# Two-expert transformer layer: the second feed-forward expert on a pair of tiles, tokens moving

**Profiler page.** The page is one execution under the profiler, slowest core; times in us unless marked ns, Lnnn a source line. Parts: engine busy times, 40 slices in busy tenths (PEclk is TensorE's granted clock), DMA queues, the critical chain, the costliest instruction groups (busy, mean ns, idle before and its releaser), DMA issues. The chain is left out here.

```text
span 1035.2 us, 13311 instructions
## 1 busy us (share of the span) xinstructions
PE 918.1 (89%) x4636; PEld 628.6 (61%) x4636; DVE 524.8 (51%) x931; ACT 413.3 (40%) x808; POOL 177.3 (17%) x190
## 2 busy tenths in 40 slices
PE   6758997999999899999999889999998766989996
PEld 5647884555557533333333468888876655767774
DVE  4246556566624675888886252222223534344543
ACT  3343231445542145777777533131212413243331
POOL 2447332005221103200000014040203000000000
PEclk9979997899999766999999989999999999799998
DMA  9834378766540415443300311020022231010000
GB/s 330 301 136 143 99 229 216 172 175 154 144 103 3 130 42 160 94 97 84 79 7 2 139 45 54 1 92 0 1 92 77 71 125 42 1 41 11 21 21 31
DMA packets 90691, 97.38 MB, mean 94 GB/s; under 512 B 22888, under 2 KB 61620, under 8 KB 90612
## 3 DMA queue, kind: packets, MB, share of 16 engines
q1 hardware_dynamic: 88688, 93.74, 31.1%
q10 hardware_dynamic: 1796, 2.50, 0.7%
q0 software_dynamic: 128, 0.10, 0.0%
HBM read 70.76 MB, written 25.17 MB: 93 GB/s over the span
## 5 line engine op out<-in xcount | busy, mean ns | idle before, releaser
L1718 DVE TENSOR_REDUCE row_max<-pair 128x1 f32<-128x1024 f32 x128 | 153.5, 1221 | 42.1 <-PE pair L872 39.6
L1351 ACT ACTIVATE cprobs<-work 128x512 f32<-128x512 f32 x174 | 97.4, 598 | 39.8 <-PE work L882 38.8
L1316 ACT ACTIVATE probs<-pair 128x512 f32<-128x512 f32 (+3 forms) x128 | 49.4, 437 | 65.4 <-PE pair L783 61.8
L898 PE MATMUL acc<-cprobs,v_cross 128*32 128x512 f32 x512 | 74.3, 654 | 0.1
L882 PE MATMUL work<-q_cross,k_cross 50*128 50x512 f32 x174 | 65.8, 451 | 6.6 <-ACT cprobs L1351 5.5
L626 PE MATMUL pair<-actT_hi,ff_hi 128*128 128x512 f32 (+1 forms) x176 | 70.6, 401 | 0.0
L872 PE MATMUL pair<-k_cross,q_cross 48*128 48x512 f32 x256 | 66.3, 516 | 4.8 <-DVE row_max L1718 3.9
L627 PE MATMUL pair<-actT_lo,ff_hi 128*128 128x512 f32 (+1 forms) x176 | 70.5, 401 | 0.0
L628 PE MATMUL pair<-actT_hi,ff_lo 128*128 128x512 f32 (+1 forms) x176 | 70.2, 399 | 0.0
L872 PEld LDWEIGHTS pair<-k_cross,q_cross 48*128 48x128 f32 x256 | 26.1, 201 | 69.4 <-issue 58.3
L1957 POOL TENSOR_TENSOR ff_lo<-ff_raw,ff_hi 128x1536 fp32r<-128x1536 f32 (+3 forms) x13 | 38.3, 2950 | 152.1 <-ACT ff_hi L1198 152.1
(11 more groups left out here) (350 smaller groups left out, 2207.1 us busy)
## 6 DMA issues: line engine op xcount, KB each, us to landing
q_self<-q_scr SPq DMA_DIRECT2D x48, 128.0 KB, 3.1
k_self<-k_scr SPq DMA_DIRECT2D x48, 128.0 KB, 3.2
cv_scr<-cv_tile SPq DMA_DIRECT2D x8, 512.0 KB, 9.1
v_scr<-v_tile SPq DMA_DIRECT2D x8, 512.0 KB, 3.6
v_self<-v_scr SPq DMA_DIRECT2D x16, 256.0 KB, 3.6
k_cross<-ck_scr SPq DMA_DIRECT2D x32, 128.0 KB, 2.7
v_cross<-cv_scr SPq DMA_DIRECT2D x16, 256.0 KB, 3.6
q_cross<-cq_scr SPq DMA_DIRECT2D x32, 128.0 KB, 3.4
```

What stands on the lines that cost most here:

```text
L898: mm = pe.matmul(acc[(2 * j + h) * 32:(2 * j + h + 1) * 32, :], vs[:, block_no * 32:(block_no + 1) * 32], cross_prob(u, 2 * r + j, h), sta ...
L1316: free(act.activation(probs[:, n % 4, j, r * P:L], acc[:, r * P:L], ACT.Exp, scale=scale), ("self", "T", u, r, j))
L1351: free(act.activation(cross_prob(u, r, h), acc[:, :], ACT.Exp, scale=scale), ("cross", "T", u, r, h))
L1718: free(dve.tensor_reduce(row_max[:, u % 2, j, i:i + 1], acc[:, :, :].rearrange("p a b -> p (a b)"), AX, ALU.max, negate=True), product)
```

**Old kernel.**

| What | Value |
|---|---|
| Median of the runs | 1043.03 us |
| The profiled execution: its time, its span | 1037.32 us, 1035.2 us |
| TensorE, VectorE, ScalarE, GpSimd busy | 918.1 (89%), 524.8 (51%), 413.3 (40%), 177.3 (17%) us |
| TensorE busy, 700 to 740 us (first expert) | 20.00 of each 20 us |
| TensorE busy, 850 to 855 us (second expert) | 0.04 of 5 us |
| Granted clock, 835 to 840 us and 855 to 860 us | 0.77 and 0.72 |
| High part of a 128x1536 weight piece, ScalarE | 1478 ns |
| Low part of the same, VectorE | 1755 ns |

**Task.**

```python
# self attention and cross attention leave hidden_states: 2 batches of 512 tokens, 512 wide; I = 1376
vm = expert_mask(token_type_ids)[..., None]      # 1 for tokens of the "vision" expert
mi = rms_norm(hidden_states, ln_post_attn_w)
v_out = jax.nn.silu(mi @ v_gate) * (mi @ v_up) @ v_down
l_out = jax.nn.silu(mi @ l_gate) * (mi @ l_up) @ l_down
hidden_states = hidden_states + jnp.where(vm, v_out, l_out)
# a second block follows: attention over a projected memory, a gate, an RMS norm
```

**Modification.** The second expert gets the form of the first. Tiles 3 and 7 of the two batches are taken together: the weights are stationary, 256 tokens (two runs of 128) move, the hidden block comes out with hidden columns on the partitions, and no transposes are left. Its blocks continue the first expert's numbering, banks and semaphores; the hidden ring becomes eight slots of 256 tokens; the downs of a cut come after the second block of the next cut (those of the first expert's last cut after the first). A cut's first block waits for its gate and up pieces only, its downs for the rest. The other six tiles stand under a branch at the end of each cut, as three pairs, with buffers, semaphores and the two work banks of their own, so that no counts have to be made up where they are skipped. The load of `wm_raw`, which shares memory with `silu_t` and `hid_t`, now waits for the last two blocks.

```diff
+        ring2_hi = sb_at("ring2_hi", [P, 2 * RING, 2 * P], F32R, area_c)
+        ring2_lo = sb_at("ring2_lo", [P, 2 * RING, 2 * P], F32R, area_c + 8 * KB)
+        other_silu = sb_at("other_silu", [P, 2 * P], F32, area_b + 6 * KB)
+        other_hid = sb_at("other_hid", [P, 2 * P], F32, area_b + 7 * KB)
+        other_hi = sb_at("other_hi", [P, 3, 2 * P], F32R, area_b + 8 * KB)
+        other_lo = sb_at("other_lo", [P, 3, 2 * P], F32R, area_b + 11 * KB)
...
+        LAST = (TB - 1, T - 1)
+        OTHERS = [(i, TB + i) for i in reversed(range(TB - 1))]
+        FF_CUTS = [(0, f, b) for f in range(len(FS)) for b in range(B)] + [(1, f, 0) for f in range(len(FS))]
+        FF_BLOCKS = [(*cut, i) for cut in FF_CUTS for i in range((FS[cut[1]] + P - 1) // P)]
+        blocks_of = {cut: [q for q, at in enumerate(FF_BLOCKS) if at[0:3] == cut] for cut in FF_CUTS}
+        tiles_of = {(e, f, b): [b * TB + i for i in range(TB)] if e == 0 else list(LAST) for e, f, b in FF_CUTS}
         FF_ORDER = []
-        for q, (f, b, i) in enumerate(FF_BLOCKS):
-            FF_ORDER.append(("block", q))
-            if i == 0 and q:
-                FF_ORDER += [("down", (*FF_BLOCKS[q - 1][0:2], t)) for t in range(TB)]
-        FF_ORDER += [("down", (*FF_CUTS[-1], t)) for t in range(TB)]
-        FF_FIRST = len(FS) * T
-
-        FF_SKEW = FF_FIRST - len(FF_BLOCKS)
+        for c, cut in enumerate(FF_CUTS):
+            for q in blocks_of[cut]:
+                FF_ORDER.append(("block", q))
+                if c and q == blocks_of[cut][FF_CUTS[c - 1][0]]:
+                    FF_ORDER += [("down", (FF_CUTS[c - 1], t)) for t in tiles_of[FF_CUTS[c - 1]]]
+            if cut[0] == 1:
+                FF_ORDER.append(("others", cut[1]))
+        FF_ORDER += [("down", (FF_CUTS[-1], t)) for t in tiles_of[FF_CUTS[-1]]]
+        SECOND = blocks_of[(1, 0, 0)][0]
...
+        def ring_at(q):
+            w = block_rows(q)
+            if q < SECOND:
+                return ring_hi[0:w, q % RING, :], ring_lo[0:w, q % RING, :]
+            n = (q - SECOND + RING) % (2 * RING)
+            return ring2_hi[0:w, n, :], ring2_lo[0:w, n, :]
+
+        def ring_reader(q):
+            if q < SECOND + RING:
+                return FF_BLOCKS[q - RING][0:3] if q >= RING else None
+            return FF_BLOCKS[q - 2 * RING][0:3] if q >= SECOND + 2 * RING else FF_BLOCKS[SECOND - 1][0:3]
+
+        def pieces_at(q):
+            e, f, b, i = FF_BLOCKS[q]
+            c = ff_cuts.index((e, f)) + 1
+            if c == len(ff_cuts):
+                return []
+            number, cut = len(weight_pieces(ff_cuts[c])), ff_cuts[c]
+            if e == 0:
+                n = b * ((FS[f] + P - 1) // P) + i - 1
+                return [(cut, n)] if 0 <= n < number else []
+            return [(cut, i)] if i < 2 else [(cut, n) for n in range(2, number)]
+
+        def tokens(act_, e, k, b):
+            if e == 0:
+                return act_[:, k, b * L:(b + 1) * L]
+            return pair_tokens(act_, k, *LAST)
+
+        def pair_tokens(act_, k, t0, t1):
+            return act_[:, k, :].rearrange("p (b n) -> p b n", b=B)[:, :, t0 * P:(t0 + 1) * P]
...
             def block_product(q):
-                f, b, i = FF_BLOCKS[q]
+                e, f, b, i = FF_BLOCKS[q]
                 if i == 0 and b == 0:
-                    wait_weights(pe, (0, f))
-                if i == 0 and f == 0:
+                    wait_weights(pe, (e, f), len(weight_pieces((e, f))) - 2)
+                if i == 0 and f == 0 and e == 0:
                     for t in range(b * TB, (b + 1) * TB):
                         wait_emptied(pe, ("actT", "mlp", t))
                 product = ("block", q)
                 acc = claim(pe, product, (PR0, PR1)[q % 2])
-                s, w = cut_at[(0, f)][0], block_rows(q)
+                s, w, n = cut_at[(e, f)][0], block_rows(q), (L, 2 * P)[e]
                 for g in range(2):
+                    dst = acc[0:w, g, 0:n] if e == 0 else acc[0:w, g, 0:n].rearrange("p (b n) -> p b n", b=B)
                     for k in range(KH):
                         c0 = (2 * k + g) * FS[f] + i * P
-                        mm = three(pe, acc[0:w, g, :], both(ff_hi[s], ff_lo[s], slice(None), slice(c0, c0 + w)),
-                                   both(actT_hi, actT_lo, slice(None), k, slice(b * L, (b + 1) * L)), k == 0, k == KH - 1)
+                        mm = three(pe, dst, both(ff_hi[s], ff_lo[s], slice(None), slice(c0, c0 + w)),
+                                   (tokens(actT_hi, e, k, b), tokens(actT_lo, e, k, b)), k == 0, k == KH - 1)
                 fill_done(mm, product)
 
-            def first_down(f, b, t):
-                s, a = cut_at[(0, f)][0], KH * 2 * FS[f]
-                qs = [q for q, at in enumerate(FF_BLOCKS) if at[0:2] == (f, b)]
-                if t == 0:
+            def down(cut, t):
+                e, f, b = cut
+                s, a, qs = cut_at[(e, f)][0], KH * 2 * FS[f], blocks_of[cut]
+                at = tiles_of[cut].index(t)
+                if at == 0:
+                    wait_weights(pe, (e, f))
                     pe.wait_ge(ring_ready, qs[-1] + 1)
-                product = ("down", 0, f, b * TB + t)
-                acc = claim(pe, product, (A0, A1)[t % 2])
+                product = ("down", e, f, t)
+                acc = claim(pe, product, (A0, A1)[at % 2])
                 for i, q in enumerate(qs):
-                    w, cols = block_rows(q), slice(t * P, (t + 1) * P)
-                    mm = three(pe, acc[:, :], (ring_hi[0:w, q % RING, cols], ring_lo[0:w, q % RING, cols]),
+                    w, (hi, lo), cols = block_rows(q), ring_at(q), slice(at * P, (at + 1) * P)
+                    mm = three(pe, acc[:, :], (hi[:, cols], lo[:, cols]),
                                (ff_hi[s][0:w, a + i * H:a + (i + 1) * H], ff_lo[s][0:w, a + i * H:a + (i + 1) * H]),
                                i == 0, i == len(qs) - 1)
                 fill_done(mm, product)
 
+            def others(f):
+                s, a, nb = cut_at[(1, f)][0], KH * 2 * FS[f], (FS[f] + P - 1) // P
+                n = len(OTHERS) * (blocks_of[(1, f, 0)][0] - SECOND)
+                d = 2 * len(OTHERS) * f
+                wait_weights(pe, (1, f))
+                for place_ in (W0, W1):
+                    pe.wait_ge(bank_freed[place_], fills[place_])
+                for pair in OTHERS:
+                    for i in range(nb):
+                        w = min(P, FS[f] - i * P)
+                        if n:
+                            pe.wait_ge(others_hid_done, n)
+                        for g in range(2):
+                            dst = banks[W0][0:w, g * 2 * P:(g + 1) * 2 * P].rearrange("p (b n) -> p b n", b=B)
+                            for k in range(KH):
+                                c0 = (2 * k + g) * FS[f] + i * P
+                                mm = three(pe, dst, both(ff_hi[s], ff_lo[s], slice(None), slice(c0, c0 + w)),
+                                           (pair_tokens(actT_hi, k, *pair), pair_tokens(actT_lo, k, *pair)), k == 0, k == KH - 1)
+                        n += 1
+                        mm.then_inc(others_filled, 1)
+                    pe.wait_ge(others_ready, n)
+                    for at in range(2):
+                        if d:
+                            pe.wait_ge(others_added, d)
+                        cols = slice(at * P, (at + 1) * P)
+                        for i in range(nb):
+                            w = min(P, FS[f] - i * P)
+                            mm = three(pe, banks[W1][:, :], (other_hi[0:w, i, cols], other_lo[0:w, i, cols]),
+                                       (ff_hi[s][0:w, a + i * H:a + (i + 1) * H], ff_lo[s][0:w, a + i * H:a + (i + 1) * H]),
+                                       i == 0, i == nb - 1)
+                        d += 1
+                        mm.then_inc(others_down, 1)
+                pe.wait_ge(others_added, d)
             for what, u in FF_ORDER:
                 if what == "block":
                     block_product(u)
+                elif what == "down":
+                    down(*u)
                 else:
-                    first_down(*u)
-
-            for group in FF_GROUPS:
-                before = list(fills)
-                if len(group) == T - B:
                     with pe.If(vision[T] > 0):
-                        feed_forward(group)
-                    with pe.Else():
-                        for p_ in range(H0):
-                            pe.wait_ge(bank_filled[p_], before[p_])
-                            pe.sem_inc(bank_filled[p_], fills[p_] - before[p_])
-                else:
-                    feed_forward(group)
-                ff_fills[group] = (before, list(fills))
...
             def next_piece(nxt, i):
+                c = ff_cuts.index(nxt)
                 if i == 0:
-                    c = ff_cuts.index(nxt) - 1
                     act.wait_ge(raw_in[cut_at[nxt][0]], raw_count[nxt])
```

(210 more changed lines are left out.)

52 lines of the change are left out of this document (1 added, 51 removed).

**Predicted.** It took the second expert to be bound by TensorE's columns and, a third of the time, hand-overs. 47 us against 70.8, ring_lo covered, gave 26 us at most; less about 10, some 16: 1027 us, 8 in 10 between 1017 and 1036.

**Outcome.** New time over old: 0.9745, so faster.

The changed kernel took 1020.85 us (median of 5 runs, 1016.74 to 1035.07), the kernel before 1049.7 us (1042.86 to 1056.36) beside it. The ratio is 0.9745, 95% interval 0.9692 to 0.9798: faster. The same kernel timed again gave 1025.03 against 1044.75 us, ratio 0.9836 (0.9749 to 0.9924).

The account below looks back on a forecast made before the run.

Parts of the forecast that it names:

- The path: Second expert: some 16 us saved, all on the path, since the next stage follows directly; wm_raw load may cost a microsecond.
- The columns: Second expert on TensorE: cuts of 384 at 12.8 us each and the last at 8.5 us, 47 us against 70.8.
- The 10 us taken off: Second expert: about 10 us deducted from the 26 us for remaining branches and the ScalarE and VectorE work behind each block.
- the 26 us at most: Second expert: upper limit of the saving, 47 us of matmuls against 70.8, with 2.8 us of ring_lo covered.
- Four branches at 1.5 to 2 us each: Skipped branches of the second expert: all four stay, at 1.5 to 2 us each, against 9.9 us in three before.
- The 2.8 us of ring_lo covered: TensorE's 2.8 us wait for the first expert's last ring_lo is covered by the block put before it.
- About 4.2 us of VectorE for each block: Behind each second-expert block: low part of 1.76 us on VectorE plus the block's own steps, 4.2 us, as TensorE needs.
- The other side: Second expert: branches 5 us each, chain 3 us per cut, late wm_raw 1 us; about 1050 us; slower by over 2% 0.03.
- The size: Whole kernel: some 16 us saved in the second expert, 1027 us predicted; within 2% 0.71, faster by over 2% 0.26.

**Why the prediction was right.**

**The main cause.** The stretch from the first expert's last block to the next stage fell from 79.5 to 63.1 us, by 16.4 us, in two halves of like size. The branch that skips the six other tiles, with the semaphore counts made up behind it, cost 11.4 us in the old form (79.5 us with it, 68.1 with those tiles left out of the program) and costs 3.3 us in the new one, which makes up no counts (63.1 and 59.8 us): 8.1 us. Without any branch the old form takes 68.1 and the new one 59.8 us: 8.3 us from the form. Each half is good to some 2 us, by how differently the granted clock fell behind like waits. The form paid here only because the cuts run into one another: with the downs put right behind their own cut's blocks the stretch took 80.7 us, and the kernel's time was that of the kernel before (ratio 1.0003, 0.9951 to 1.0055).

The branch itself became no shorter. TensorE's sequencer runs ahead of its matmuls (in the changed kernel the third branch starts at 836.44 us, the last matmul ahead of it at 838.42 us) and shows the branch under its line of the kernel, first the kernel before, then the changed one (shortest, median and longest of four in ns):
```profile
L1040 PEldq COMPARE_BRANCH  x4: 438/3288/3417, 810.4 to 864.7; - x4
...
L1034 PEldq COMPARE_BRANCH  x4: 2265/3460/3714, 807.7 to 846.1; - x4
```
What went is what stood behind it. In the trace of the kernel before six raises of semaphores follow each branch, 0.15 us apart (behind the first from 813.75 to 814.65 us), there is a stop of 2.9 us among those behind the third branch (851.40 to 854.31 us), and behind the fourth TensorE waits 1.15 us for VectorE's counts. Together that is 3 x 0.9 + 2.9 + 1.15 = 6.8 us of the 8.1 us, an estimate; the new form with made-up counts was not run.

**The path.** The prediction had the whole saving on the path, since the next stage follows directly. Right: what is behind the stretch took 167.5 us before and 166.8 us after.

**The columns.** Gate and up at 0.12 us per matmul of 256 columns and downs at 0.23 us were to make 47 us. Right: in the changed kernel the former start 0.12 us apart and the latter 0.23 us. With the first expert's last downs (24 x 0.23 = 5.5 us) that is 52.5 us; the measured 63.1 us leave 10.6 us: 8.5 us of listed waits and about 2 us of low clock, for which the prediction had no term.

**The 10 us taken off.** From the 26 us at most, which counted 2.8 us of waiting for ring_lo (the low part of a hidden block) as covered, the prediction took some 10 us. The sum held, two of its terms did not: that it came out is in part luck, since branches priced too high made up for a wait and a low clock priced at nothing. (1) Four branches at 1.5 to 2 us each, 6 to 8 us: mis-sized, they cost 3.3 us. Two show as gaps, 2.9 us together; behind the first cut TensorE waits 1.8 us for weights, with the branch and without it, and behind the last no gap shows. (2) The 2.8 us of ring_lo covered by the block put ahead of the first expert's last downs: failed. TensorE waited 3.8 us for a bank (where a down product adds up) instead, and restarted at a lower clock (0.66 from 800 to 805 us); with those downs put back in front of the block the stretch took 63.2 us, the same. (3) About 4.2 us of VectorE for each block, as much as TensorE needs: right in size. In the changed kernel's VectorE timeline the products start 4.0 us apart while a low part stands behind each:
```profile
794.67 2.58 DVE L1764 TENSOR_TENSOR ring_lo<-hid_t,ring_hi 128x256 fp32r<-128x256 f32 x1 [0.54 <-ACT ring_hi L1404]
797.18 1.75 DVE L1770 TENSOR_TENSOR ff_lo<-ff_raw,ff_hi 128x1536 fp32r<-128x1536 f32 x1
798.85 1.40 DVE L1749 SCALAR_TENSOR_TENSOR hs<-acc,is_l,hs 128x512 f32<-128x512 f32 x2
...
807.55 0.42 DVE L1759 TENSOR_TENSOR hid_t<-pair,silu_t 128x256 f32<-128x256 f32 x1 [2.49 <-ACT silu_t L1398]
...
811.57 0.42 DVE L1759 TENSOR_TENSOR hid_t<-pair,silu_t 128x256 f32<-128x256 f32 x1
...
815.58 0.42 DVE L1759 TENSOR_TENSOR hid_t<-pair,silu_t 128x256 f32<-128x256 f32 x1
```
It shows on TensorE once, as 1.8 us of waiting for the second cut's weights. The first three lines are what TensorE's wait for the bank is made of: the adds that free it stand behind a ring_lo of 2.58 us and a low part of 1.75 us.

**The other side.** A slower kernel, about 1050 us, needed 5 us per branch, 3 us per cut from ScalarE and VectorE, and a late load of wm_raw. None came: the four branches cost 3.3 us together, the next cut's weights held TensorE once, for 1.8 us, and the later load held nothing: its first transpose starts 0.23 us after the last down.

**The size.** 16 us were forecast from the stretch and 16.4 us are there, 1.6% of 1043 us; 1020.85 us lies in the range. The first timed ratio, 0.9745, is 2.5%; the second, of the same kernel, 0.9836. Nothing in the traces outside the stretch answers to the difference of some 10 us: between the trace of the kernel before and the second of the changed kernel no other part differs by more than 0.7 us. What differs from one execution to the next, in a part of the program that is the same, is how long TensorE stays at half clock in cross attention: in two traces of the changed kernel the granted clock from 420 to 430 us was 0.50 and 0.94, and cross attention took 247.2 and 235.6 us. At a like mean clock the changed kernel is 17.1 us ahead (an estimate from a straight line through 24 runs, 95% from 15.6 to 18.6), which is the stretch within its error. That the clock made the rest of the first ratio is likely, but not shown: the five runs of the kernel before in that timing have no clock on record.

**What to carry to other kernels.**

A branch whose body is always skipped is not free: price it by the idle of TensorE in front of the next matmul, and keep the counts of the skipped part off the common semaphores. A form with operands ready as the next product's stationary side paid here only with another cut's work between a block and its down; the queue of every engine has to be ordered for that, and whether another order of VectorE's would take away the last waits was not tried. Judge a change of 1 to 2% by the stretch that it touches and by the traces at a like clock, when executions of one program spread by as much.

**What the runs showed of the hardware.**

TensorE's sequencer spent 2.27 to 3.71 us on each branch over a skipped block in the changed kernel; the gap between matmuls was 1.27 and 1.62 us at two of them, with no semaphores to make up, and none showed at the others. The Trainium skill, Runtime: NRT & Kernel Launch, section Instruction fetch mechanics, says that a taken branch to a target outside the prefetched window must fetch it before execution goes on; the traces agree: the packets of kind instruction on DMA queue 8 are 49 in the changed kernel and 41 with the skipped code left out, and one of 16 KB starts 0.9 to 1.0 us after each of the first three branches starts and takes 1.0 to 1.3 us. What fills the rest of a branch's time no row shows.

A ring_lo of 128x256 took 2.58 us where its like takes 0.43 us. GpSimd's low part of weights had started before it and ended at 793.49 + 3.48 = 796.97 us, and ring_lo ended at 797.25 us. Timeline of GpSimd, changed kernel:
```profile
793.49 3.48 POOL L1886 TENSOR_TENSOR ff_lo<-ff_raw,ff_hi 128x1536 fp32r<-128x1536 f32 x1 [8.61 <-ACT ff_hi L1184]
```
The Trainium skill, SBUF — State Buffer, section Who interferes with whom, says that a VectorE instruction with two SBUF inputs contends with a GpSimd instruction that reads SBUF, and that issue order decides which of two blocks; the trace agrees: ring_lo, which reads hid_t and ring_hi, came second and took the 2.58 us, the same in the changed kernel's first trace. In the kernel before no ring_lo started while a low part of GpSimd ran (two started just ahead of one), and all 22 took 0.69 us.

The granted clock behind waits of TensorE: in the changed kernel it was 0.66 behind the 3.8 us for the bank, and 1.00 behind the gaps of 1.27 and 1.62 us.
```profile
800.00:805.00 5.00, 5.00 (x20) 4.08 (x19) 1.69 (x3) 0.00 (x0) 0.00 (x0) 0.66 1.04 382
```
With the first expert's last downs put back it was 0.66 from 810 to 815 us behind 2.9 us, and with the downs right behind their own cut 0.66 from 850 to 855 us behind 1.9 us; the kernel before kept 1.00 behind its 2.8 us for ring_lo.
